# The last batch's second-layer queries written straight into the stacked operand, three copies in column tiles

**Profile.** The page is one execution under the profiler, slowest core; times in us unless marked ns, Lnnn a source line. Parts: engine busy times, 40 slices in busy tenths (PEclk is TensorE's granted clock), DMA queues, the critical chain, the costliest instruction groups (busy, mean ns, idle before and its releaser), DMA issues.

```text
span 287.2 us, 7258 instructions; the slowest of 8 cores (284.6 to 287.2 us)
## 1 busy us (share of the span) xinstructions
PE 276.8 (96%) x2850; PEld 242.5 (84%) x2850; DVE 185.8 (65%) x572; ACT 135.4 (47%) x306; POOL 54.2 (19%) x105
## 2 busy tenths in 40 slices
PE   7899999999999999999999999999999999899997
PEld 4598898669999889799999889889888987787875
DVE  2757688651459798654397879653689885028733
ACT  1446515744322666833323777643131385346650
POOL 0903920000283000000490000002470001040000
PEclk9999999999999999999999999999999999999999
DMA  6996855497465204823481415115471002651001
GB/s 155 290 250 176 198 74 199 122 292 157 108 152 127 64 4 103 215 76 92 110 184 41 150 26 127 43 45 120 100 202 43 4 24 44 143 132 35 2 5 40
DMA packets 21764, 32.10 MB, mean 112 GB/s; under 512 B 5564, under 2 KB 17306, under 8 KB 21723
## 3 DMA queue, kind: packets, MB, share of 16 engines
q1 hardware_dynamic: 17154, 22.66, 29.8%
q0 software_dynamic: 3552, 7.83, 13.0%
q10 hardware_dynamic: 1024, 1.15, 1.4%
HBM read 11.93 MB, written 0.57 MB: 44 GB/s over the span
## 4 chain that ended last, share of the span: by engine, by line
PE 75%; DMA 9%; ACT 6%; DVE 5%; SPq 2%; issue 2%; POOL 0%; DVEq 0%; ACTq 0%
PE ring_banks L1001 41%; PE outputs_pair L1154 9%; PE ring_banks L1115 8%; PE ring_banks L1131 7%; PE ring_banks L1011 5%; DMA prob<-in_w_v_ip_dram 4%; ACT prob L603 3%; DMA prob<-in_w_k_text_dram 3%; PE outputs_pair L1115 2%; PE ring_banks L1262 2%; DVE row_max L792 2%; DMA k_st<-k_lo 1%; DMA q_st<-max_rows 1%; ACT prob L609 1%; SPq L379 1%
## 5 line engine op out<-in xcount | busy, mean ns | idle before, releaser
L1001 PE MATMUL ring_banks<-w_hi,ctx_hi 128*125 128x320 f32 (+1 forms) x128 | 41.7, 326 | 1.5 <-DVE w_lo L714 1.2
L1131 PE MATMUL ring_banks<-q_st,k_st 103*125 103x224 f32 x240 | 39.9, 285 | 0.5 <-DMA q_st<-max_rows 0.4
L809 DVE TENSOR_TENSOR prob<-ring_banks,semT 125x448 f32<-125x448 f32 x60 | 34.3, 618 | 8.7 <-PE ring_banks L1131 8.0
L1001 PE MATMUL ring_banks<-w_hi,ctx_lo 128*125 128x320 f32 (+1 forms) x128 | 39.6, 309 | 0.0
L1001 PE MATMUL ring_banks<-w_lo,ctx_hi 128*125 128x320 f32 (+1 forms) x128 | 39.6, 309 | 0.0
L1115 PE MATMUL ring_banks<-k_st,q_st 96*112 96x376 f32 (+1 forms) x130 | 37.0, 355 | 1.7 <-ACT max_rows L523 0.4
L1154 PE MATMUL outputs_pair<-prob,val 125*17 125x112 f32 x1280 | 37.4, 260 | 1.1 <-ACT prob L603 0.7
L603 ACT ACTIVATE prob<-prob 125x448 f32<-125x448 f32 x60 | 32.7, 581 | 11.5 <-DVE prob L809 11.1
L797 DVE CUSTOM_DVE_ANT_0 ring_banks<-ring_banks,sem_f 112x298 f32<-112x298 f32 x80 | 37.3, 466 | 0.0
L1131 PEld LDWEIGHTS ring_banks<-q_st,k_st 103*125 103x125 f32 x240 | 33.3, 188 | 4.7 <-issue 2.9
L1154 PEld LDWEIGHTS outputs_pair<-prob,val 125*17 125x17 f32 x1280 | 28.6, 97 | 7.4 <-ACT prob L603 3.0
(11 more groups left out here) (141 smaller groups left out, 484.2 us busy)
## 6 DMA issues: line engine op xcount, KB each, us to landing
ctx_in<-in_ctxT_dram SPq DMA_DIRECT2D x4, 752.0 KB, 6.2
k_st<-k_hi POOLq DMA_DIRECT2D x16, 141.0 KB, 2.8
k_st<-k_hi SPq DMA_DIRECT2D x16, 141.0 KB, 3.1
q_st<-q_hi SPq DMA_DIRECT2D x24, 84.0 KB, 2.3
k_st<-k_hi POOLq DMA_DIRECT2D x16, 94.0 KB, 2.3
k_st<-k_hi SPq DMA_DIRECT2D x16, 94.0 KB, 2.2
q_st<-q_hi SPq DMA_DIRECT2D x24, 56.0 KB, 2.4
wq<-in_Wq_dram SPq DMA_DIRECT2D x2, 576.0 KB, 10.3
```

Of the source, the lines that this page charges most:

```text
L809: nc.vector.tensor_tensor(prob[0:CT, n % 3, c * GROUP_W:(c + 1) * GROUP_W].rearrange("p (h s) -> p h s", h=4), bank(b, "exp", 0, g, c)[0:C ...
L1001: last = nc.tensor.matmul(dst, *terms[t], start=(t == 0), stop=(t == n - 1))
L1131: last = nc.tensor.matmul(t[0:CT, r * PAIR_W:r * PAIR_W + PAIR_W], k_st[place][0:K_EXP, p, c * CT:c * CT + CT], q_st[place][0:K_EXP, p, :] ...
```

**Old kernel.**

| | before |
|---|---|
| median of 3 runs | 291.14 us (289.77 to 308.32) |
| the profiled execution's own time | 288.97 us |
| its span on the slowest core | 287.2 us (cores 284.6 to 287.2) |
| TensorE busy | 276.8 us (96%) |
| VectorE busy | 185.8 us (65%) |
| ScalarE busy | 135.4 us (47%) |
| GpSimd busy | 54.2 us (19%) |
| granted TensorE clock | 1.0 on all cores |
| chain that ended last | TensorE 75%, DMA 9%, ScalarE 6%, VectorE 5% |

**Computes.**

```python
# x (32,112,320), ctx (32,375,512); 20 heads of 16
def layer0(x, ctx):                        # text = ctx[:, :77], ip = ctx[:, 77:]
    q = x @ Wq
    text_out = softmax(q_h @ (text @ Wk)_h.T / 4) @ (text @ Wv)_h
    sem = softmax(q @ (text @ Wk).T / 4) @ text @ ip.T / 4
    ip_out = (softmax(q_h @ (ip @ Wk_ip)_h.T / 4 + 0.5 * sem) * side) @ (ip @ Wv_ip)_h
    return (text_out + ip_out) @ Wout + bout + x

def layer1(x, ctx):                        # text = ctx[:, :367], ip = ctx[:, 367:]
    q = x @ w_q
    out_text = softmax(q_h @ (text @ w_k)_h.T / 4) @ (text @ w_v)_h
    out_ip = softmax(q_h @ (ip @ w_k_ip)_h.T / 4 + mask_of(boxes)) @ (ip @ w_v_ip)_h
    return (out_text + out_ip) @ w_out + b_out + x

return layer1(layer0(x, ctx), ctx)
```

**Change tried.** For batch 3, layer 1, the step `q.1` and the four stacking steps `qs.1.0` to `qs.1.3` are dropped. In their place stand three steps `qb.0`, `qb.1` and `qb.2`, for the pairs 0-1, 2-5 and 6-9. TensorE writes each pair's 32 query columns three times, into partitions 0-31, 32-63 and 64-95 of one bank. ScalarE writes the scaled high part of all 96 rows into `q_st`, once for each head of the pair; VectorE overwrites rows 32-63 by the low part. The maxima of this layer are taken in the order of the pairs (0, 2, 4, ... instead of 0, 8, 2, 10, ...) and wait for the blocks. The list of steps is laid anew for all batches. It keeps all other steps and the same filler products; 570 steps instead of 572. Of the list only the part around the change is shown.

```diff
+LAST_PAIRS = ((0, 2), (2, 6), (6, PAIRS))
+LAST_OF_HALF_BY_BLOCK = (10, 18)
...
-2.fill.1.305 3.oT.0.2 3.ks.1.2 3.begin.v.1.0 3.ks.1.1 2.exp.1.0.1 3.ks.1.0 2.exp.1.0.2 3.hsT.0 2.exp.1.1.0 3.out.0 2.fill.1.313 3.qs.1.0 3.xT.1
-2.exp.1.1.1 3.qs.1.2 3.q.1 2.pv.1.0 3.v.1.0 2.exp.1.1.2 2.exp.1.2.0 3.begin.v.1.1 3.v.1.1 2.exp.1.2.1 3.v.1.2 3.max.1.0 3.ks.1.3 3.max.1.8 2.pv.1.1
-3.max.1.2 2.exp.1.2.2 3.max.1.10 2.exp.1.3.0 3.max.1.4 2.exp.1.3.1 3.max.1.6 2.exp.1.3.2 2.pv.1.2 3.mT.1.0 3.qs.1.1 2.exp.1.4.0 3.max.1.16 2.exp.1.4.1
-2.exp.1.4.2 3.max.1.18 2.pv.1.3 3.max.1.12 3.max.1.14 2.pv.1.4 3.exp.1.0.0 3.exp.1.0.1 2.oT.1.0 3.exp.1.0.2 3.mT.1.1 2.oT.1.1 3.exp.1.1.0 3.exp.1.1.1
...
+2.fill.1.305 3.extra 2.exp.1.0.0 3.oT.0.2 3.begin.v.1.0 2.exp.1.0.1 2.exp.1.0.2 3.hsT.0 3.v.1.0 3.out.0 2.fill.1.313 2.exp.1.1.0 3.xT.1 2.exp.1.1.1
+2.exp.1.1.2 3.qb.0 3.qb.1 3.qb.2 3.ks.1.0 2.pv.1.0 2.exp.1.2.0 3.begin.v.1.1 3.v.1.1 2.exp.1.2.1 3.max.1.0 3.v.1.2 3.max.1.2 3.max.1.4 2.pv.1.1
+3.max.1.6 3.masked 2.exp.1.2.2 3.max.1.8 2.exp.1.3.0 2.exp.1.3.1 3.max.1.10 2.exp.1.3.2 2.pv.1.2 3.mT.1.0 3.max.1.12 2.exp.1.4.0 2.exp.1.4.1
+3.max.1.14 2.pv.1.3 2.exp.1.4.2 3.max.1.16 3.max.1.18 2.pv.1.4 3.exp.1.0.0 3.exp.1.0.1 2.oT.1.0 3.mT.1.1 3.exp.1.0.2 2.oT.1.1 3.exp.1.1.0 3.exp.1.1.1
...
-    BACK = ("max", "mT", "oT", "hsT", "out", "xT")
+    BACK = ("max", "mT", "oT", "hsT", "out", "xT", "qb")
...
@@ scalar
+            def query_block(b, n):
+                first, end = LAST_PAIRS[n]
+                if n == 0:
+                    act.wait_ge(*freed(b, "exp", 0, GROUPS - 1, NT - 1))
+                act.wait_ge(*filled(b, "qb", n))
+                src = bank(b, "qb", n)[0:AUX, 0:(end - first) * S].rearrange("p (a s) -> p a s", s=S)
+                for e in range(2):
+                    scaled(q_st[0][0:AUX, first:end, e * S:e * S + S], src, parity[0:AUX, e:e + 1]).then_inc(last_q_hi_done, 1)
@@ vector
+            def query_block(b, n):
+                first, end = LAST_PAIRS[n]
+                src = bank(b, "qb", n)[PART:2 * PART, 0:(end - first) * S].rearrange("p (a s) -> p a s", s=S)
+                dve.wait_ge(last_q_hi_done, 2 * (n + 1))
+                for e in range(2):
+                    now = q_st[0][PART:2 * PART, first:end, e * S:e * S + S]
+                    last = nc.vector.scalar_tensor_tensor(now, src, parity[PART:2 * PART, e:e + 1], f32(now), ALU.mult, ALU.subtract)
+                last.then_inc(free(b, "qb", n), 1)
@@ tensor
+            def query_block(b, n):
+                evacuated(b, "xT", 1)
+                t = claim(b, "qb", n)
+                first, end = LAST_PAIRS[n]
+                for p in range(first, end):
+                    for k in range(KC):
+                        for third in range(3):
+                            last = nc.tensor.matmul(t[PART * third:PART * third + PART, (p - first) * S:(p - first) * S + S],
+                                                    wq[:, 1, k, PART * p:PART * p + PART], rowT[:, k, :], start=(k == 0), stop=(k == KC - 1))
+                last.then_inc(full(b, "qb", n), 1)
...
@@ tensor, max_of_head
                 if p < QUADS and r == 0:
 
                     pe.wait_ge(k_stacked[lay][p], STACK * (b + 1))
+                if (b, lay) == (B - 1, 1):
+                    for n, (first, end) in enumerate(LAST_PAIRS):
+                        if p == first:
+                            evacuated(b, "qb", n)
+                elif p < QUADS and r == 0:
                     pe.wait_ge(q_stacked[lay][p], STACK * (b + 1))
...
@@ tensor, step_of_pe
-                    evacuated(b, "max", lay, LAST_OF_HALF[lay][half])
+                    evacuated(b, "max", lay, (LAST_OF_HALF_BY_BLOCK if (b, lay) == (B - 1, 1) else LAST_OF_HALF[lay])[half])
```

More of the change, by code:

```diff
@@ L53 @@
 ORDER = """
[L54 to L85, removed]
@@ L86 @@
-3.pv.0.1 3.exp.0.3.0 3.exp.0.3.1 3.exp.0.3.2 3.pv.0.2 3.exp.0.4.0 3.exp.0.4.1 3.exp.0.4.2 3.pv.0.3 2.fill.1.303 3.pv.0.4 3.oT.0.0 3.oT.0.1 2.exp.1.0.0
-2.fill.1.305 3.oT.0.2 3.ks.1.2 3.begin.v.1.0 3.ks.1.1 2.exp.1.0.1 3.ks.1.0 2.exp.1.0.2 3.hsT.0 2.exp.1.1.0 3.out.0 2.fill.1.313 3.qs.1.0 3.xT.1
-2.exp.1.1.1 3.qs.1.2 3.q.1 2.pv.1.0 3.v.1.0 2.exp.1.1.2 2.exp.1.2.0 3.begin.v.1.1 3.v.1.1 2.exp.1.2.1 3.v.1.2 3.max.1.0 3.ks.1.3 3.max.1.8 2.pv.1.1
-3.max.1.2 2.exp.1.2.2 3.max.1.10 2.exp.1.3.0 3.max.1.4 2.exp.1.3.1 3.max.1.6 2.exp.1.3.2 2.pv.1.2 3.mT.1.0 3.qs.1.1 2.exp.1.4.0 3.max.1.16 2.exp.1.4.1
@@ L90 @@
-2.exp.1.4.2 3.max.1.18 2.pv.1.3 3.max.1.12 3.max.1.14 2.pv.1.4 3.exp.1.0.0 3.exp.1.0.1 2.oT.1.0 3.exp.1.0.2 3.mT.1.1 2.oT.1.1 3.exp.1.1.0 3.exp.1.1.1
-3.exp.1.1.2 2.oT.1.2 3.pv.1.0 3.qs.1.3 3.exp.1.2.0 3.exp.1.2.1 3.exp.1.2.2 3.pv.1.1 3.exp.1.3.0 3.exp.1.3.1 3.exp.1.3.2 3.pv.1.2 3.exp.1.4.0
-3.exp.1.4.1 3.exp.1.4.2 2.hsT.1 3.pv.1.3 3.pv.1.4 3.oT.1.0 3.oT.1.1 3.oT.1.2 2.out.1 3.hsT.1 2.store.1 3.store.1 3.out.1 2.fill.7.324
+0.ks.0.0 0.ctx.0.0 0.qs.0.0 0.ctx.0.1 0.weight.0 0.warm.0 0.ctx.0.2 0.weight.1 0.ks.0.1 0.kt.0 0.gram.0 0.k.0.0 0.weight.2 0.k.0.1 0.weight.3 0.q.0
@@ new lines @@
+0.k.0.2 0.weight.4 0.v.0.0 0.tp.0 0.weight.5 0.v.0.1 0.tpT.0 0.qs.0.1 0.begin.v.0.2 0.tpn.0 0.masks.0 0.v.0.2 0.sem.0 0.ks.0.2 0.max.0.0 0.begin.v.0.3
+0.max.0.1 0.max.0.8 0.max.0.9 0.v.0.3 0.max.0.2 0.max.0.3 0.begin.k.1.0 0.qs.0.2 0.max.0.10 0.ks.0.3 0.max.0.11 0.begin.k.1.1 0.max.0.4 0.max.0.5
+0.k.1.0 0.semT.0 0.max.0.6 0.qs.0.3 0.max.0.7 0.max.0.16 0.k.1.1 0.begin.v.1.1 0.mT.0.0 0.max.0.17 0.max.0.18 0.begin.v.1.0 0.max.0.19 0.max.0.12
+0.ones.0 0.v.1.0 0.residual.0 0.max.0.13 0.v.1.1 0.exp.0.0.0 0.max.0.14 0.exp.0.0.1 0.load.0 0.exp.0.0.2 0.aux.1 0.max.0.15 1.next 0.aux.0 0.v.1.2
@@ new lines @@
+0.exp.0.1.0 0.exp.0.1.1 0.pv.0.0 0.mT.0.1 0.exp.0.1.2 0.exp.0.2.0 0.ipk.1 0.exp.0.2.1 0.exp.0.2.2 0.wo.0 0.load.1 0.kip 0.pv.0.1 0.masked 0.exp.0.3.0
+0.exp.0.3.1 0.exp.0.3.2 0.pv.0.2 0.exp.0.4.0 0.exp.0.4.1 0.exp.0.4.2 0.pv.0.3 0.ks.1.3 1.ctx.0.0 0.qs.1.3 0.wq.1 1.ctx.0.1 0.ks.1.0 0.ipkT.1 0.mask.1
+0.pv.0.4 0.oT.0.0 0.ks.1.2 0.ks.1.1 1.qs.0.3 0.oT.0.1 1.kt.0 0.oT.0.2 1.ctx.0.2 0.ipv.1 1.qs.0.0 0.hsT.0 1.v.0.0 0.out.0 1.q.0 0.xT.1 0.extra 1.k.0.0
+0.q.1 1.k.0.1 1.k.0.2 1.v.0.1 1.tp.0 0.max.1.0 1.tpn.0 0.qs.1.0 0.max.1.8 1.begin.v.0.2 0.qs.1.1 1.gram.0 0.max.1.2 1.v.0.2 0.max.1.10 0.qs.1.2
@@ new lines @@
+1.tpT.0 0.max.1.4 1.begin.v.0.3 0.max.1.6 1.v.0.3 0.max.1.16 1.sem.0 0.mT.1.0 0.max.1.18 1.begin.k.1.0 0.max.1.12 1.qs.0.1 0.max.1.14 1.k.1.0
+1.begin.k.1.1 1.ks.0.2 0.mT.1.1 1.max.0.0 0.exp.1.0.0 1.max.0.1 1.k.1.1 0.exp.1.0.1 1.max.0.8 1.max.0.9 0.exp.1.0.2 1.max.0.2 0.exp.1.1.0 0.exp.1.1.1
+0.exp.1.1.2 1.max.0.3 0.pv.1.0 1.max.0.10 0.exp.1.2.0 1.max.0.11 0.exp.1.2.1 1.qs.0.2 0.exp.1.2.2 1.max.0.4 1.max.0.5 1.ks.0.0 0.pv.1.1 1.max.0.6
+0.exp.1.3.0 1.max.0.7 1.max.0.16 2.next 0.pv.1.2 1.mT.0.0 1.max.0.17 0.exp.1.3.1 0.exp.1.3.2 1.max.0.18 1.max.0.19 1.semT.0 1.ks.1.0 1.max.0.12
@@ new lines @@
+0.exp.1.4.0 1.ks.0.1 0.exp.1.4.1 1.max.0.13 0.exp.1.4.2 1.max.0.14 0.pv.1.3 1.max.0.15 1.exp.0.0.0 1.exp.0.0.1 0.pv.1.4 1.ks.0.3 1.mT.0.1 0.oT.1.0
+1.exp.0.0.2 1.ks.1.3 1.exp.0.1.0 1.exp.0.1.1 1.v.1.0 1.exp.0.1.2 0.oT.1.1 0.oT.1.2 1.exp.0.2.0 1.exp.0.2.1 1.pv.0.0 1.masked 1.pv.0.1 1.begin.v.1.1
+0.hsT.1 1.exp.0.2.2 1.exp.0.3.0 1.v.1.1 1.exp.0.3.1 1.exp.0.3.2 1.ks.1.1 1.ks.1.2 1.pv.0.2 1.exp.0.4.0 1.exp.0.4.1 1.exp.0.4.2 0.store.1 0.out.1
+1.pv.0.3 1.pv.0.4 1.kip 1.residual.0 1.oT.0.0 1.oT.0.1 1.oT.0.2 2.q.0 1.hsT.0 1.v.1.2 1.extra 2.ctx.0.0 2.ctx.0.1 1.out.0 2.qs.0.0 2.ctx.0.2 2.qs.0.2
@@ new lines @@
+2.qs.0.3 2.kt.0 1.qs.1.1 1.xT.1 2.k.0.0 1.q.1 2.ks.0.0 2.k.0.1 1.qs.1.3 2.k.0.2 2.v.0.0 2.tp.0 1.max.1.0 1.max.1.8 2.tpn.0 2.gram.0 1.max.1.2
+1.max.1.10 2.tpT.0 2.qs.0.1 2.begin.v.0.1 1.max.1.4 2.sem.0 1.max.1.6 2.v.0.1 1.qs.1.0 1.max.1.16 2.begin.v.0.2 2.ks.0.3 1.qs.1.2 1.max.1.18 2.v.0.2
+1.mT.1.0 1.max.1.12 1.max.1.14 2.begin.k.1.1 2.begin.k.1.0 2.ks.0.2 1.mT.1.1 2.max.0.0 2.max.0.1 2.k.1.0 2.max.0.8 2.k.1.1 3.next 2.semT.0 1.exp.1.0.0
+2.max.0.9 2.max.0.2 2.max.0.3 2.begin.v.0.3 1.exp.1.0.1 2.v.0.3 2.max.0.10 2.max.0.11 2.ks.0.1 1.exp.1.0.2 1.exp.1.1.0 2.max.0.4 1.exp.1.1.1 2.max.0.5
@@ new lines @@
+1.pv.1.0 2.max.0.6 1.exp.1.1.2 2.max.0.7 1.exp.1.2.0 2.max.0.16 1.exp.1.2.1 1.pv.1.1 2.mT.0.0 2.max.0.17 1.exp.1.2.2 2.max.0.18 1.exp.1.3.0
+1.exp.1.3.1 2.max.0.19 1.pv.1.2 1.exp.1.3.2 2.max.0.12 1.exp.1.4.0 2.max.0.13 1.exp.1.4.1 2.max.0.14 2.ks.1.1 1.exp.1.4.2 2.max.0.15 1.pv.1.3 1.pv.1.4
+2.mT.0.1 2.exp.0.0.0 2.kip 2.exp.0.0.1 1.oT.1.0 2.exp.0.0.2 1.oT.1.1 2.exp.0.1.0 2.v.1.0 2.exp.0.1.1 2.exp.0.1.2 2.begin.v.1.1 1.oT.1.2 2.exp.0.2.0
+2.masked 2.exp.0.2.1 2.pv.0.0 2.pv.0.1 2.exp.0.2.2 2.ks.1.0 2.ks.1.2 2.exp.0.3.0 2.v.1.1 1.hsT.1 2.exp.0.3.1 2.exp.0.3.2 3.qs.0.1 2.exp.0.4.0 2.pv.0.2
@@ new lines @@
+2.exp.0.4.1 2.exp.0.4.2 1.out.1 3.qs.0.0 2.pv.0.3 2.extra 2.ks.1.3 1.store.1 2.pv.0.4 2.oT.0.0 2.oT.0.1 2.v.1.2 2.oT.0.2 3.ctx.0.0 2.residual.0 3.q.0
+2.hsT.0 3.kt.0 2.out.0 3.ctx.0.1 3.ctx.0.2 2.xT.1 2.fill.2.304 2.qs.1.1 2.q.1 3.k.0.0 3.k.0.1 3.k.0.2 2.max.1.0 2.max.1.8 3.gram.0 2.max.1.2
```

(11 more changed lines are left out.)

**After the run.** The edit cost 1.4% of the run time.

The changed kernel takes 294.09 us in the median of 4 runs (293.46 to 295.11), the kernel before 290.68 us; the ratio is 1.0141, with a 95% interval of 1.0106 to 1.0175, so it is about 4.1 us slower. (Disturbed runs such as the one of 308.32 us before are not in the ratio.)

A forecast was written before the change was run, and what follows sets the result against it. TensorE was taken to set the pace where the change acts; +1.5 us for column tiles less 0.7 us from the list gave +0.8 us on 291.14, 291.9 us, lowered to 291.6 us for the quickest run, range 288.2 to 294.6 us.

The forecast's parts named there:

- Transfers are hidden: Last batch's second-layer query: stacking transfers are covered by value products and scores, so removing them saves almost nothing.
- The price of the column tiles: Last batch's second-layer query: 90 narrow products add 4.0 us of TensorE work, some 2.5 us come back, net +1.5 us.
- the 6.3 us assumed: Narrow query products on TensorE: 30 rows of three at 0.19 to 0.23 us, 5.7 to 6.9 us, 6.3 in the middle.
- 2.5 us were to come back: Last batch's row maxima: a value product moved among them, and half a product ahead of the query, absorb some 2.5 us.
- 2 us each were forecast: ScalarE and VectorE get about 2 us more work each, mostly beside TensorE.
- The new list: Order of steps over the whole span: guessed to win 0.7 us of TensorE's 10.4 us idle time, give or take 1 us.
- The favourable case: Strongest way to a faster kernel: cheaper rows, maxima without gaps and recovered idle time, ending at 289.3 us; no own chance.
- cheaper rows: Favourable case, narrow query products: rows of three cost 0.19 us each.
- 1.9 us of gaps: Favourable case, last batch's row maxima on VectorE: they run without their 1.9 us of gaps.
- 1.5 us from the list: Favourable case, order of steps: the new list recovers 1.5 us of TensorE's idle time.
- the full clock: TensorE where the change acts, between 245 and 260 us: busy 14.22 of 15 us at the full granted clock.

**Why the prediction held for the column tiles and missed the whole.**

**The main cause.** The stacked queries of batch 1's first layer are sent in four quarters. The new list sends quarter 2 last of the four, and quarter 3 early. Heads 4 and 5 need quarter 2, and heads 6 and 7, which come about 1.5 us later, quarter 3. TensorE therefore waits up to 1.8 us at 100 us of the span, and on one to three of the eight cores its granted clock is halved behind the wait. Exchanging these two steps in the changed kernel brought it from 1.0141 to 1.0015 of the time before (290.16 against 290.14 us), and the same exchange in the kernel before, with nothing else, made it slower by 0.6%, 1.7 us. With the new list in front and the old end behind, without any column tiles, the kernel took 292.76 us against 290.14 us, 0.95% over the one before. So about two thirds of the loss has nothing to do with how the queries are written. The ratio of 1.0015 leaves less than the 0.42% that the column tiles cost by themselves; its interval (0.9985 to 1.0044) holds both, and in that kernel's trace the last stage is still 1.2 us longer.

**Transfers are hidden, so removing them saves next to nothing: nothing speaks against it.** No run removed them alone. With the old list in front and the column tiles at the end, the kernel was 0.42% slower than before (290.93 against 290.14 us).

**The price of the column tiles, 4.0 us more TensorE work, of which 2.5 us are absorbed, +1.5 us: the net was right, the way to it partly luck.** The 90 narrow products took 5.9 us instead of the 6.3 us assumed, 3.6 us more than the 2.26 us of the full-width product. The stage from the last query product to batch 2's last output product grew by about 1.6 us (31.3 to 32.9 us, the means of the cores), and the kernel with only this part by 1.2 us. But 2.5 us were to come back mainly because a value product (one product of the last batch's value projection) fills the gaps between the row maxima. The gaps between the row maxima did not close; they grew from 1.9 to 2.8 us, because the value product that was put among them stands behind the first maximum and delays the second. What was absorbed lay ahead of the maxima: one and a half value products moved away from between the query and the first maximum product, which so came 8.95 us after the query's start instead of 8.77 us, in spite of the 3.6 us of added work. VectorE got 2.7 us more work and ScalarE 1.0 us, where 2 us each were forecast.

**The new list, taken as -0.7 us give or take 1 us: the step that failed.** It was a guess from the sum of idle time (10.4 us), and it had the wrong sign: the new list ahead of the last stage, timed with the old end, costs +2.8 us. The sum of idle time tells what a list might win. What it can lose is seen only transfer by transfer: when each one is issued and lands, and when its reader asks. Before, on the slowest core, the last quarter landed at 100.9 us for products at 101.28 us, a margin of 0.4 us (0.1 to 0.7 us over the cores). The whole list shows that this quarter and the one that is wanted two heads earlier change places. The first of those earlier heads, head 4, started at 99.49 us, 1.4 us before that landing, so a wait of over 1 us could have been forecast; 1.1 to 1.8 us were measured with the exchange alone. The prediction worked out a term for the list around the change alone. The rest of the new list, ahead of the column tiles, brings some 0.3 us between 120 and 248 us (128.3 instead of 128.6 us) and, once the two quarters are exchanged, costs nothing.

**The range.** The forecast of 291.6 us missed the measured 294.09 us by 2.5 us; the time lay within the stated 288.2 to 294.6 us, near its upper end. The forecast of +0.8 us for the whole was a fifth of what was measured. The favourable case was put at 289.3 us, which its own terms do not give: +1.5 us less 0.6 us for cheaper rows, 1.9 us of gaps and 1.5 us from the list is 288.6 us, or 291.1 us if the 1.9 us stand in place of the 2.5 us. Nothing else was worked out from it.

**The clock.** The prediction took the full clock for granted, as every core had it before. Behind a wait of 1.52 us for the quarter, core 0's granted clock was 0.50, the lower of its two levels (1.2 GHz instead of 2.4), from 103 to 106 us, while its TensorE was busy all the time. The cores with the halved clock took 49.6 to 50.5 us for the stage around it (batch 0's second query product to its last output product), those with waits of 1.3 to 1.8 us and the full clock 48.1 to 48.8 us, and a core without wait 47.2 us. The time is that of the slowest core, so one core is enough; in each of the changed kernel's four runs there were one to three. The Trainium skill, page "TensorE: Matmul & The Clock Gate", section "HAM oscillation — how this bites in real kernels", says that a TensorE that waits for a transfer between groups of products can be throttled, so that the next group starts at the low rate. This trace agrees, with waits shorter than those of the example there. It does not always happen: a core that waited 1.8 us kept its clock, and one that waited 1.2 us, in the changed kernel with the 752 KB context load moved later, lost it.

**How late is the last quarter?** From issue to landing its high parts take 2.0 to 2.6 us before and after the change. The Trainium skill, page "DMA: Bandwidth & Descriptors", section "Anatomy of one DMA — SWDGE (gpsimd) path", gives a fixed cost of about 2.0 us per transfer, for the queue of GpSimd. The rows here, from SyncE's queue, come to much the same. The low part, of the same size, takes 2.6 to 3.3 us in the kernel before and 2.4 to 4.15 us in the changed one. That was first put down to the 752 KB context load issued right behind it; with the load issued 16 us later it was still 2.9 to 3.75 us, so the load is at most a small part of it (3.8 to 3.5 us in the median). What the traces show instead is one packet of 16 KB on the DMA queue named "instruction": in 52 of 56 core traces (eight cores of seven kernels) it starts within the low part's transfer, and the part lands 1.0 to 1.4 us after the packet's end. Where the packet was over before the issue, the part took 2.0 us. No run moved the packet alone, so this is argued from the traces and not shown by an experiment, and why the packet comes when it does is open. Moving the load went with a drop of the ratio from 1.0141 to 1.0079, some 1.8 us by two intervals that overlap, with shorter waits (0.5 to 1.3 us) and fewer cores with the halved clock (three cores in nine runs, against ten cores in four).

**What to carry to other kernels.**

When a list of steps is laid anew, compare for each transfer when it lands and when its first reader asks, with the margins of the trace before; a quarter that lands 0.4 us ahead of its reader can't change places with one that is wanted 1.5 us earlier. Take the landing from several cores: here the same transfer took from 2.0 to 4.7 us. Send the parts in the order in which they are read, and judge an order by its tightest margin, not by the sum of idle time. A change that comes with a new order should be timed in two halves, the order alone and the change alone: here the halves were 2.8 and 1.2 us, and the visible change was the smaller one.

**What the runs showed of the hardware that was not expected.**

- Behind waits of 1.2 to 2.0 us in a TensorE that was otherwise busy, the granted clock fell to half for some 3 us on some cores and not on others, with the same program: on three of eight cores in the profiled run of the changed kernel, on none in ten runs once the two quarters were exchanged. The stage was 0.8 to 2.4 us longer on these cores than on those with a comparable wait.
- Three column tiles side by side, each 32 columns wide with 112 moving columns in float32, took 0.2 us a row (5.86 us for 177 of the 180 instructions of 30 rows), less than a full-width product of the same kind (2.26 us for 9, 0.25 us). Writing three copies of ten pairs this way cost 2.6 times the one full-width product.
- One packet of 16 KB on the DMA queue named "instruction" takes 0.9 to 1.6 us, and a transfer of 56 KB on SyncE's queue that is in flight when it starts lands only 1.0 to 1.4 us after its end: 2.6 to 4.7 us after the issue in 52 core traces, against 2.0 us where the packet was over before the issue (one core). A large load issued behind the transfer is not needed for this: without it the transfer took 2.9 to 3.75 us.
